# Layer 1's experts: TensorE loops over two slots instead of eight and reads the rows' places from a table

## The edit

- On TensorE, layer 1's loops have turns of two slots: 15 turns in each phase, and 6 straight slots behind them; the straight code loads its offsets every two slots, and phase 1's first turn is no longer straight code. Layer 0 and the other engines keep their loops.
- The place of a slot's rows in X is read from a table in SBUF, `row_at`, that GpSimd writes with three iotas at the start; TensorE loads two entries into registers behind the `output` of each even slot, and the transposes read X at that register's address.
- SyncE waits for each slot's rows in turn, on the semaphore that TensorE waited on before, and adds one to `arrived`; TensorE waits for `arrived` to reach s + 1.

```diff
--- before.py
+++ after.py
@@ -126,6 +126,7 @@
         scatter_row = sb("scatter_row", [P, max(STILES)], U32)
         slot_expert = sb("slot_expert", [1, TOPK * max(KEYS)], I32)
         slot_block = sb("slot_block", [1, TOPK * max(KEYS)], I32)
+        row_at = sb("row_at", [1, SLOTS[1] + 4], I32)
         ex = sb("ex", [P, TOPK * (12 * E + 1)])
         ex_i = sb("ex_i", [P, TOPK * 3 * E], I32)
         soft_cols = sb("soft_cols", [P, 3 * GT])
@@ -213,6 +214,7 @@
         y_gathered = [sem(f"y_gathered_{k}") for k in range(4)]
         rows_in = [sem(f"rows_in_{k}") for k in range(RING)]
         early_in, early_from = y_gathered[0:(EARLY + 3) // 4], 16 * TOPK * TILES // 4
+        arrived = sem("arrived")
         scattered = [sem(f"scattered_{k}") for k in range(RING)]
         own = sem("dve_own")
 
@@ -324,23 +326,26 @@
 
             return [(n // RUN[L], n % RUN[L]) for n in range(s, min(s + more, SLOTS[L]))]
 
-        def all_slots(eng, L, table, per, ahead, slot, apart=()):
+        def all_slots(eng, L, table, per, ahead, slot, apart=(), turn=None):
+
+            step = turn or SU
+            T = turn or TURN[L]
+            turns = (BIG[L] - 2) // T
 
             def by_number(f, first, last):
-                for s in range(f * RUN[L] + first, f * RUN[L] + last, SU):
-                    es = of_slots(eng, table, L, phase(s, L, SU + ahead), per)
-                    for u in range(SU):
+                for s in range(f * RUN[L] + first, f * RUN[L] + last, step):
+                    es = of_slots(eng, table, L, phase(s, L, step + ahead), per)
+                    for u in range(step):
                         slot(s + u, s + u, 0, es[u:u + ahead + 1])
 
             for f in range(PHASES[L]):
-                T = TURN[L]
                 begin = 1 if f in apart else 0
                 by_number(f, 0, begin * T)
-                with eng.Fori(begin, TURNS[L]) as i:
+                with eng.Fori(begin, turns) as i:
                     es = of_slots(eng, table, L, [(f, i * T + u) for u in range(T + ahead)], per)
                     for u in range(T):
                         slot(f * RUN[L] + i * T + u, f * RUN[L] + u, i, es[u:u + ahead + 1])
-                by_number(f, TURNS[L] * T, RUN[L])
+                by_number(f, turns * T, RUN[L])
 
         def rows_of(k):
 
@@ -459,6 +464,13 @@
                         sp.wait_ge(o_ev[L], at(s + 1))
                         sp.dma_start(yslots[s * SLOT:(s + 1) * SLOT, :].rearrange("(a p) d -> p a d", p=P),
                                      o_sb[:, u * ST * D:(u + 1) * ST * D].rearrange("p (a d) -> p a d", a=ST)).then_inc(stored[u], 16)
+            for s in range(SLOTS[1]):
+                early = s - RUN[1]
+                if 0 <= early < EARLY:
+                    sp.wait_ge(early_in[early // 4], early_from + 16 * ST * min(4, EARLY - early // 4 * 4))
+                else:
+                    sp.wait_ge(rows_in[s % RING], 16 * ST * (s // RING + 1))
+                sp.sem_inc(arrived, 1)
             for j in range(RING):
                 sp.wait_ge(scattered[j], 16 * ST * (SLOTS[1] // RING))
 
@@ -505,6 +517,11 @@
                     ins = nc.gpsimd.iota(t_, pattern=pat, base=base, channel_multiplier=cm,
                                          allow_small_or_imprecise_dtypes=True)
                     step(ins)
+                place = 2 * ST * ROW
+                for first, n_, pat, base in ((0, SLOTS[1], [[0, SLOTS[1] // RING], [place, RING]], 0),
+                                             (SLOTS[1], 4, [[place, 4]], 0),
+                                             (RUN[1], EARLY, [[place, EARLY]], RING * place)):
+                    step(nc.gpsimd.iota(row_at[:, first:first + n_], pattern=pat, base=base, channel_multiplier=0))
                 pool.sem_inc(const_ready, 1)
 
             def inverse_root(g):
@@ -694,6 +711,8 @@
             credit(pe, by_pe)
             mm = nc.tensor.matmul
             pe.wait_ge(const_ready, 1)
+            place_regs, now = [], [None, None]
+
             def column_sums(L):
 
                 pe.wait_ge(gnn_in[L], 48)
@@ -876,18 +895,14 @@
                                   start=g % batches == 0 and b == 0, stop=(g + 1) % batches == 0 and b == BATCH - 1)
                     last.then_inc(inv_mm[L], 1)
 
-                def turn_over(s, u, i):
-
-                    v = u % TURN[L]
+                def turn_over(s, u, i, place):
+
                     if L == 0:
                         loop_wait(pe, gathered[u % SU], i * (16 * ST) + 16 * ST * (u // SU + 1))
                         source = [gat[:, (u % SU * ST + a) * 512:(u % SU * ST + a + 1) * 512] for a in range(ST)]
-                    elif isinstance(s, int) and RUN[1] <= s < RUN[1] + EARLY:
-                        pe.wait_ge(early_in[(s - RUN[1]) // 4], early_from + 16 * ST * min(4, EARLY - (s - RUN[1]) // 4 * 4))
-                        source = [token_row(ST * (RING + s - RUN[1]) + a, 0, D).bitcast(F16) for a in range(ST)]
                     else:
-                        loop_wait(pe, rows_in[u % RING], i * (16 * ST) + 16 * ST * (u // RING + 1))
-                        source = [token_row(ST * (u % RING) + a, 0, D).bitcast(F16) for a in range(ST)]
+                        loop_wait(pe, arrived, s + 1)
+                        source = [cut(X[:].bitcast(F16), place + a * (2 * ROW), 2 * D) for a in range(ST)]
                     for j in range(4):
                         for a in range(ST):
                             last = nc.tensor.transpose(bank[u % 2][:, (j * ST + a) * (P // 2):(j * ST + a + 1) * (P // 2)].bitcast(F16),
@@ -925,23 +940,35 @@
                                           stop=fc == FC - 1 and n == 2)
                     last.then_inc(o_mm[L], 1)
 
+                def places(s):
+
+                    if not place_regs:
+                        place_regs.extend(pe.alloc_register(f"place_{k}") for k in range(2))
+                    pe.reg_load(place_regs, cut(row_at, s, 2))
+                    return [pe.snap(r, min_val=0, max_val=(RING + EARLY - 1) * 2 * ST * ROW) for r in place_regs]
+
                 def slot(s, u, i, es):
 
                     output(s, u, es[0])
+                    if L == 1 and u % 2 == 0:
+                        now[:] = places(s + 3)
                     if u + 3 < SLOTS[L]:
-                        turn_over(s + 3, u + 3, i)
+                        turn_over(s + 3, u + 3, i, now[u % 2])
                     if u + 2 < SLOTS[L]:
                         hidden(s + 2, u + 2, es[2])
 
                 pe.wait_ge(split_done[L], at(E if L else 2 * E))
                 pe.wait_ge(slots_ready[L], at(1))
                 first = of_slots(pe, slot_block, L, phase(0, L, 2), 8 * F)
-                turn_over(0, 0, 0)
+                turn_over(0, 0, 0, 0)
                 hidden(0, 0, first[0])
-                turn_over(1, 1, 0)
-                turn_over(2, 2, 0)
+                turn_over(1, 1, 0, 2 * ST * ROW)
+                turn_over(2, 2, 0, 4 * ST * ROW)
                 hidden(1, 1, first[1])
-                all_slots(pe, L, slot_block, 8 * F, 2, slot, (1,))
+                if L == 0:
+                    all_slots(pe, L, slot_block, 8 * F, 2, slot)
+                else:
+                    all_slots(pe, L, slot_block, 8 * F, 2, slot, (), 2)
 
 
         @block.scalar
```

## The computation

```python
x = x + _L0_gnn_ref(_layernorm(x, axis=-1), adj, L0_gnn_W, L0_gnn_a)
x = x + _L0_ffn_ref(_layernorm(x, axis=-1), L0_ffn_router_w, ...)
x = x + _L1_gnn_ref(_layernorm(x, axis=-1), adj, L1_gnn_W, L1_gnn_a)
x = x + _L1_ffn_ref(_layernorm(x, axis=-1), L1_ffn_Wg, ...)

def _L1_ffn_ref(x, Wg, bg, bias, W1, b1, W2, b2):
    x_flat = x.reshape(-1, D_MODEL)                       # 8192 x 256
    gate_logits = x_flat @ Wg + bg + bias                 # 8 experts
    topk_vals, topk_idx = jax.lax.top_k(gate_logits, TOP_K)
    topk_w = jax.nn.softmax(topk_vals, axis=-1)
    combine = (one_hot(topk_idx, NUM_EXPERTS) * topk_w[..., None]).sum(axis=1)
    h = jax.nn.relu(jnp.einsum('td,edh->teh', x_flat, W1) + b1)   # 512 hidden
    y = jnp.einsum('teh,ehd->ted', h, W2) + b2
    return jnp.einsum('ted,te->td', y, combine).reshape(x.shape)
```

## The kernel as it stood

| what | value |
|---|---|
| time, median of 3 (lowest to highest) | 1354.21 us (1352.22 to 1357.95) |
| the profiled execution: its time, its span | 1348.95 us, 1347.2 us |
| TensorE busy, share of the span | 1094.2 us, 81% |
| VectorE, ScalarE, GpSimd busy | 935.1, 570.9, 798.8 us |
| L910 (hidden), layers 0 and 1: busy, count | 313.2 us, 2784 |
| L924 (output), layers 0 and 1: busy, count | 300.9 us, 2544 |

### One profiled run, no edit

How to read it: one execution, slowest core, us unless ns; L and a number is a source line. 1 busy time by engine, 2 the same in 40 slices (tenths; PEclk the granted TensorE clock), 3 DMA queues, 4 the chain that set the end, 5 groups by cost and what they waited for, 6 DMA issues and landing times. The chain is left out here.

```text
span 1347.2 us, 31506 instructions
## 1 busy us (share of the span) xinstructions
PE 1094.2 (81%) x9392; PEld 906.5 (67%) x9393; DVE 935.1 (69%) x1758; ACT 570.9 (42%) x1252; POOL 798.8 (59%) x830
## 2 busy tenths in 40 slices
PE   5988758289999995466778377669999989899996
PEld 4766547148888884345656264359889978688995
DVE  3788778866777774358877687956677656576664
ACT  2655457722222221468998485302222222222221
POOL 3466667017666662777771173036777766777774
PEclk8998955559999998679999657769999999899998
DMA  9310125005555554335654354444555654544441
GB/s 277 77 48 25 39 102 178 11 13 153 166 164 165 160 167 129 101 89 144 183 141 102 96 187 140 49 110 150 181 181 187 187 141 120 157 138 137 138 140 35
DMA packets 121968, 172.00 MB, mean 128 GB/s; under 512 B 35715, under 2 KB 94606, under 8 KB 121617
## 3 DMA queue, kind: packets, MB, share of 16 engines
q0 software_dynamic: 34528, 101.46, 26.6%
q1 hardware_dynamic: 79136, 69.27, 17.0%
q10 hardware_dynamic: 8208, 0.07, 1.0%
HBM read 102.45 MB, written 71.44 MB: 129 GB/s over the span
## 5 line engine op out<-in xcount | busy, mean ns | idle before, releaser
L1140 ACT ACTIVATE arena<-bank,b1T 128x256 f32<-128x256 f32 (+1 forms) x464 | 176.0, 456 | 511.0 <-PE bank L910 511.0
L910 PE MATMUL bank<-arena,WREG 128*128 128x256 f16 (+1 forms) x2784 | 313.2, 268 | 2.3 <-DVE arena L1601 2.3
L924 PE MATMUL bank<-WREG,arena 128*128 x2544 | 300.9, 273 | 13.2 <-issue 9.4
L924 PEld LDWEIGHTS bank<-WREG,arena 128*128 128x128 f16 x2544 | 245.8, 98 | 49.0 <-issue 19.6
L910 PEld LDWEIGHTS bank<-arena,WREG 128*128 x2784 | 253.8, 99 | 32.2 <-issue 3.6
L630 POOL DMA_INDIRECT X<-token_rows,gather_row x144 | 156.3, 1085 | 110.6 <-DVE scatter_row L1595 67.0
L620 POOL DMA_INDIRECT arena<-split_tokens,gather_row x136 | 134.8, 991 | 137.4 <-DVE gather_row L1591 63.2
L1607 DVE CAST arena<-arena 128x1024 f16<-128x1024 f32 (+1 forms) x140 | 82.5, 590 | 191.9 <-ACT arena L1140 191.9
L728 PE MATMUL bank<-wg_sb,arena 128*128 128x258 f32 x512 | 139.5, 419 | 41.4 <-ACT arena L956 23.8
L556 POOL DMA_INDIRECT WREG<-expert_outputs,pos_both x128 | 126.8, 991 | 61.3 <-issue 37.8
L728 PEld LDWEIGHTS bank<-wg_sb,arena 128*128 128x128 f32 x512 | 101.3, 207 | 64.9 <-ACT arena L956 25.4
(11 more groups left out here) (198 smaller groups left out, 1578.9 us busy)
## 6 DMA issues: line engine op xcount, KB each, us to landing
expert_outputs<-arena SPq DMA_DIRECT2D x68, 256.0 KB, 2.8
X<-in_x SPq DMA_DIRECT2D x16, 512.0 KB, 6.2
split_tokens<-arena SPq DMA_DIRECT2D x16, 512.0 KB, 2.9
stage_w<-in_L_ffn_W SPq DMA_DIRECT2D x16, 512.0 KB, 4.2
token_rows<-X SPq DMA_DIRECT2D x8, 1024.0 KB, 7.3
token_rows<-arena SPq DMA_DIRECT2D x16, 512.0 KB, 3.7
stage_w<-in_L_ffn_w SPq DMA_DIRECT2D x16, 256.0 KB, 2.8
X<-token_rows,gather_row POOLq DMA_INDIRECT x158, 3.7
```

Of the source, the lines that this page charges most:

```text
L910: last = mm(hb, w1_at(L, ea, wh, kc, fc), tT[:, tb:tb + width], start=n == 0, stop=n == 3 * KC - 1)
L924: last = mm(ob[a], hsrc[:, h0:h0 + P], w2_at(L, e[a % len(e)], wh, fc), start=fc == 0 and n == 0, stop=fc == FC - 1 and n == 2)
L1140: ins = A(hid[:, h0:h0 + width], bank[2 + 2 * (u % 2) + fc // 2][:, b0:b0 + width], ACT.Gelu if L == 0 else ACT.Relu, bias=cut(b1T, ea * F ...
```

## A guess before measuring

TensorE was taken to set the pace in layer 1's experts (busy 198.11 of 205 us). Jumps at 13.8 us, less some 2, plus about 1 for mixed slots gave +12 to +13 us: 1366.5 us, range 1359 to 1380.

## On the chip

New time over old: 1.0131, so slower.

The changed kernel took 1370.55 us (median of 10 runs, 1363.59 to 1377.21) against 1352.55 us of the kernel before (10 runs, 1347.54 to 1357.95) on the same chip. The ratio is 1.0131, with a 95% interval of 1.0105 to 1.0157: slower, by about 18 us. The profiled execution has a span of 1362.9 us, against 1347.2.

A forecast was written before the change was run, and what follows sets the result against it.

The forecast's parts named there:

- the jumps' 11.8 us: Layer 1's loops: 25 more jumps back, 13.8 us, less some 2 us where TensorE waits for rows anyway.
- The price is the jump back, not the register load: Turn heads of phase 0's loop: a turn's end costs about 0.57 us, through the jump back and the refilling behind it.
- 25 more jumps at 0.55 us are 13.8 us: Layer 1's loops on TensorE: 28 jumps back in place of 3, each at 0.55 us, add 13.8 us.
- 36 loads of places are hidden: Layer 1's slots: 36 loads of places, behind 24 products of 2.6 us, should be hidden like the straight code's loads.
- the term of about 1 us: Layer 1's mixed slots: two more loads behind them, where 1.38 us showed before, add about 1 us.
- adds a hop to waits that mostly ended long before: TensorE's waits for rows: SyncE's count adds only a hop to waits mostly over long before; no size given.

## Afterwards

### Why the prediction was right in direction and range, and wrong in its cause

The forecast was 1366.5 us (1359 to 1380), slower; measured were 1370.55 us against 1352.55, a ratio of 1.0131 (1.0105 to 1.0157). The time fell into the range. The kernel lost about 18 us where the sum had 12 to 13, and the reasons held only in part: that two terms came out near each other, the jumps' 11.8 us and the 10.8 us measured in their place, was luck.

**The main cause.** TensorE's sequencer, the part that issues its work, had room to spare before the change and has none after it. The transposes now read the gathered rows in X at an address in a register, and each needs an address instruction of TensorE's sequencer in front of it: eight per slot, 124 ns apart, so that eight transposes whose array time is 0.44 us take the sequencer some 1.1 us to issue (975.9 to 977.0 us in the changed kernel's trace). With fixed addresses the waits on either side of them stood as little as 0.4 us apart, behind a gap of the array (953.6 and 954.0 us in the trace of the kernel before). Together with a load of places (0.54 us per two slots) and a turn's head every two slots this fills the sequencer. Before the change the sequencer stood still for about 1.4 us behind most groups of output products, afterwards for 0.2 us. A turn of two slots took it 11.36 us where its load of the slots' offsets begins at a multiple of 16 bytes (aligned) and 12.05 us where it does not, where the array needs 11.38 us. With the transposes reading a fixed piece of the weights and the loads of places gone (this kernel leaves out the gathered rows), while the two-slot turns, all 28 jumps and SyncE's count stayed, the kernel took 1353.89 us, a ratio of 1.0018 (0.9992 to 1.0043) in place of 1.0131. With the loads of places back and seven of eight addresses fixed it was 1.0045 (1.0028 to 1.0062): taking away seven address instructions per slot gives back about two thirds of the loss. Such shares don't add up to the whole, since every run here relieves the same full sequencer: in the changed kernel aligned loads alone gave back 0.45 per cent, turns of eight slots alone 0.65.

**"The price is the jump back, not the register load": wrong.** This was read from a gap of about 0.57 us at each turn's head of the kernel before, and from a straight piece of code whose load showed no gap. The sequencer's own records show the jumps at 208 to 218 ns and the loads of ten words behind them at 1109 to 1177 ns; the straight code's load of eight words took 875 ns, and no jump stood ahead of it. The two loads in the trace of the kernel before:

```profile
L319 PEldq TENSOR_LOAD <-slot_block x1: 1122/1122/1122, 950.6 to 950.6; - x1
L319 PEldq TENSOR_LOAD <-slot_block x1: 875/875/875, 1065.0 to 1065.0; - x1
```

With its address work the straight load kept the sequencer for 1.1 us and did not show; jump, load and address work together took 1.8 us (950.1 to 951.9) and made the array 0.57 us late, so the array's queue covered an estimated 1.2 us. With every jump kept and only the loads moved to multiples of 16 bytes (334 ns in place of 1000 ns), the gaps fell from 21 to 10, none of them in phase 0's loop, and the ratio from 1.0131 to 1.0086 (1.0050 to 1.0123). The Trainium skill, in "Advanced Engine Details and Errata", section Control Flow Timing, has a compare-and-branch at about 108 ns; here the taken one takes 208 ns and the one that falls through 76 ns, and either alone is shorter than the estimated 1.2 us that the queue covers. In "Runtime: NRT & Kernel Launch", section Instruction fetch mechanics, it says that "Branching breaks sequential prefetch" where the target is outside the resident window; in this trace no packet of an instruction queue moved between 1000 and 1070 us, while a gap came at every odd turn, so fetching does not explain these gaps. The only queue with packets in that window:

```profile
q0 software_dynamic: 3809, 12.53, 58.1%
```

**"25 more jumps at 0.55 us are 13.8 us": nearly the right sum, by luck.** In phase 0 only every second turn has a gap, those whose four-word load begins 8 bytes past a multiple of 16; in phase 1 too, once the waits for rows are over. The two loops cost 4.7 and 3.9 us and the change of phase 2.2 us, 10.8 us together, where the forecast had 13.8 less 2. Part of the 10.8 us belongs to the transposes' addresses: with these fixed and no loads of places the same three stretches cost 1.9, 1.6 and 1.4 us.

**"36 loads of places are hidden": not so once the sequencer is full; and the address instructions, eight per slot, had no term at all.** That missing term is the largest error of the forecast. Both look free as long as the sequencer is ahead of the array; the forecast saw the array's 24 products behind which they stand, and not whether the sequencer had time to spare. By themselves the loads were cheap: putting them back, with one of eight addresses, took the ratio from 1.0018 to 1.0045, where the intervals overlap.

**The mixed slots: the term of about 1 us was mis-sized, it is 7.7 us.** A mixed slot holds two halves of 128 rows with an expert each. Its 48 narrow products are issued at the sequencer's pace: the first group took 3.22 us before, where the array, at the 56 ns from one transpose to the next (0.44 us for eight), would need an estimated 2.7 us. There the sequencer has no time to spare for added instructions. After the change the same group took 4.05 us, with turns of eight slots 3.87 us, with the four-word loads aligned 4.08 us, with fixed addresses and no loads of places 3.01 us. The stretches with mixed slots grew from 42.9 and 31.0 us to 47.4 and 34.3. With turns of eight slots the kernel still had a ratio of 1.0066 (1.0035 to 1.0097), so giving up the short turns alone would not have won the time back.

**SyncE's count of arrived slots "adds a hop to waits that mostly ended long before": right.** Added alone to the kernel before it gave 1352.0 us, a ratio of 1.0014 (0.9985 to 1.0042).

**Open:** what the two-slot turns cost by themselves. With addresses fixed and no loads of places the ratio's interval holds 1 and ends at 1.0043, yet in the profiled execution layer 1's slots took 434.6 us against 428.0, with gaps left at the odd turns. No run had both the aligned loads and the fixed addresses, so how the two add up is read from the sequencer's records and not from a run. That the fixed source is another tensor than the gathered rows is no likely cause: the kernel before, with SyncE's count added, read the rows at fixed addresses and lost nothing.

### What to carry to other kernels

An engine whose array is busy all the time has a second resource, the sequencer that issues to it. Before adding register addresses, loads or loop heads, look how long its records stand still behind a block of plain products (1.4 us in most slots here), and pay the new instructions from that: 124 ns per matrix instruction with a new address, 0.21 us per jump, 0.34 to 1.7 us per load of registers. Groups of narrow products (128 columns here) had no such room: the stretches with them grew by 7.7 of the 18.6 us, with 8 of the 72 slots. Where registers are loaded from a table inside a loop, lay the table out in groups of four words that begin at multiples of 16 bytes.

### What the runs showed of the hardware

- The time of a load of TensorE's registers from SBUF depends on where it begins: four words 331 to 349 ns at a multiple of 16 bytes (469 and 482 ns once each, with the transposes from a fixed source), and in the changed kernel 999 to 1011 ns 8 bytes past one in phase 0 (1005 to 1256 ns in phase 1); six words 819 to 1085 ns aligned and 1472 to 1740 ns not. Two words took about 530 to 550 ns in phase 0's loop, eight aligned words 592 to 651 ns in most places but 875 to 885 ns at slot 28 of phase 0 (762 ns once in phase 1), ten aligned 1077 to 1225 ns. The shortest of each fit a step for each group of four, where the load begins aligned, and one for each single word; the 875 ns do not, and no run tested that reading by itself.
- The array's queue hid a stop of the sequencer of 1.1 us (straight load, kernel before) and not one of 1.7 us (jump and load with the addresses fixed, 0.18 us of idle time) or 1.8 us (kernel before, 0.41 us). In "Advanced Engine Details and Errata", section Engine Queue Depths, the Trainium skill has 64 entries for TensorE; at 109 ns for a product and its weight load (2.62 us for 24), 64 entries would be an estimated 3.5 us, if each of the two takes an entry. The stops that showed here were shorter than that, and no run here counted entries.
